# Attention with a routed expert layer on one core: fewer routers ahead of the attention loop, one router or one expert beside single quads, no rotated projections

**Trace summary.** One profiled execution on the slowest core, in us unless ns is written; L12 is line 12 of the kernel. 1 busy time (PEld: TensorE's weight loads), 2 busy tenths in 40 slices (PEclk: granted clock), 3 DMA queues, 4 the chain that ended last, 5 costly groups with the idle time before them and its releaser, 6 DMA issues.

```text
span 528.7 us, 9662 instructions
## 1 busy us (share of the span) xinstructions
PE 462.8 (88%) x3385; PEld 256.3 (48%) x3385; DVE 362.3 (69%) x850; ACT 273.0 (52%) x519; POOL 263.7 (50%) x471
## 2 busy tenths in 40 slices
PE   3949996967999899789999999999999799998685
PEld 1324444533454455345555654675467446654333
DVE  3985857996587758867876678657864766585511
ACT  2523751253466545745665457445765556554451
POOL 4611200122689988879424672367337643655230
PEclk9988996796699979979999999999999999999688
DMA  5397600011342532354453466446554554432650
GB/s 159 100 270 199 159 16 0 2 46 48 113 121 66 162 93 97 117 147 125 126 164 89 87 150 179 118 87 151 154 149 85 147 137 111 81 85 52 159 162 21
DMA packets 63608, 59.92 MB, mean 113 GB/s; under 512 B 10240, under 2 KB 51892, under 8 KB 63560
## 3 DMA queue, kind: packets, MB, share of 16 engines
q1 hardware_dynamic: 55744, 55.55, 37.8%
q0 software_dynamic: 6656, 3.38, 5.0%
q10 hardware_dynamic: 1160, 0.37, 0.3%
HBM read 35.16 MB, written 26.90 MB: 117 GB/s over the span
## 4 chain that ended last, share of the span: by engine, by line
PE 58%; DVE 18%; issue 8%; ACT 7%; POOL 6%; DMA 2%; SPq 1%; POOLq 0%; DVEq 0%; ACTq 0%
PE bank L1040 14%; PE bank L1007 8%; DVE rmax L504 8%; PE bank L1028 7%; PE bank L1087 6%; PE bank L1080 5%; PE bank L963 4%; POOL ffn_rows L760 4%; PE bank L988 4%; PE bank L1009 3%; ACT probs L879 3%; PE bank L1061 2%; ACT hid L863 2%; POOL probs L772 1%; PE bank L972 1%
## 5 line engine op out<-in xcount | busy, mean ns | idle before, releaser
L504 DVE TENSOR_REDUCE rmax<-bank 128x1 f32<-128x384 f32 (+3 forms) x352 | 213.8, 636 | 106.3 <-PE bank L1009 104.4
L879 ACT ACTIVATE probs<-bank 128x512 f32<-128x512 f32 x320 | 184.2, 601 | 174.7 <-PE bank L1028 174.2
L772 POOL TENSOR_SCALAR_AFFINE_SELECT probs<-probs 128x256 f32<-128x256 f32 (+1 forms) x320 | 126.3, 492 | 181.6 <-ACT probs L879 179.4
L1007 PE MATMUL bank<-K,Q 72*128 72x512 bf16 (+3 forms) x512 | 142.5, 318 | 7.5 <-DVE rmax L504 7.5
L1028 PE MATMUL bank<-Q,K 74*128 74x512 bf16 (+3 forms) x512 | 126.8, 310 | 6.7 <-ACT probs L879 4.7
L1009 PE MATMUL bank<-maskb,identb 128*128 128x128 bf16 x512 | 103.7, 229 | 0.0
L1040 PE MATMUL bank<-probs,vaug 128*32 128x512 f32 (+3 forms) x1024 | 86.7, 485 | 6.1 <-POOL probs L772 6.1
L1028 PEld LDWEIGHTS bank<-Q,K 74*128 74x128 bf16 x512 | 45.0, 101 | 64.7 <-issue 30.8
L744 POOL DMA_INDIRECT slot_rows<-xrow,slot x64 | 63.5, 992 | 11.7 <-issue 11.7
L1007 PEld LDWEIGHTS bank<-K,Q 72*128 72x128 bf16 x512 | 51.9, 101 | 32.1 <-DVE rmax L504 16.6
L1040 PEld LDWEIGHTS bank<-probs,vaug 128*32 128x32 f32 x1024 | 32.8, 119 | 62.9 <-issue 43.9
(11 more groups left out here) (118 smaller groups left out, 409.7 us busy)
## 6 DMA issues: line engine op xcount, KB each, us to landing
Q<-q_dram SPq DMA_DIRECT2D x32, 288.0 KB
K<-k_dram SPq DMA_DIRECT2D x96, 96.0 KB
o_dram<-osb SPq DMA_DIRECT2D x28, 256.0 KB
q_dram<-parts SPq DMA_DIRECT2D x8, 384.0 KB
k_dram<-parts SPq DMA_DIRECT2D x24, 128.0 KB
ffn_rows<-probs SPq DMA_DIRECT2D x9, 256.0 KB, 4.9
slot_rows<-probs SPq DMA_DIRECT2D x8, 264.0 KB, 6.4
dsp<-slot_rows SPq DMA_DIRECT2D x8, 264.0 KB, 4.5
```

The lines of the kernel that those rows point to most:

```text
L504: v.tensor_reduce(rmax[:, j % 2, :].rearrange("p (h t) -> p h t", t=TS)[:, heads[0]:heads[-1] + 1, qt], bank_a[n % 3][:, 0:len(heads) * ke ...
L772: p.affine_select(out=tile, in_=tile, compare_op=ALU.is_ge, fill=0.0, base=0, pattern=pattern, channel_multiplier=-1).then_inc(s["probs_ma ...
L879: a.activation(probs[:, j % 2, u * 512:(u + 1) * 512], bank_b[u % 2][:], ACT.Exp, scale=SCALE).then_inc(s["exp_done"], 1)
L1007: t.matmul(bank[:, i * keys:(i + 1) * keys], Q[0:MROW, j, h, qt * P:(qt + 1) * P], K[0:MROW, j, h, 0:keys], start=True, stop=False)
```

**Starting point.**

| what | value |
|---|---|
| median time of three runs | 531.3 us (527.84 to 533.13) |
| profiled execution, its own time | 530.42 us |
| its span | 528.7 us |
| busy: TensorE, VectorE, ScalarE, GpSimd | 462.8, 362.3, 273.0, 263.7 us |
| last chain: PE, DVE, ACT, POOL | 58%, 18%, 7%, 6% |
| evictions of attention outputs (one in each quad, in the quad after) | 32, from 129.5 to 520.6 us |
| evictions from 182 to 230 us; from 243 to 300 us | 4; 4 |
| granted TensorE clock, 80 to 100 and 120 to 140 us | 0.58, 0.59 |

**Computes.**

```python
x = L0_attn_x                                  # (8, 512, 128)
xn = _layernorm(x, axis=-1)
x = x + attn(xn, Wq, Wk, Wv, Wo) + ffn(xn, rw1, rb1, rw2, rb2, ew1, eb1, ew2, eb2)

def attn(x, Wq, Wk, Wv, Wo):                   # 16 heads of 8
    q, k, v = x @ Wq, x @ Wk, x @ Wv
    q, k = _apply_rope(q), _apply_rope(k)      # t * cos + t_rot * sin, t_rot = pairs (-odd, even)
    scores = where(causal, q @ k.T / sqrt(8), -inf)
    return (softmax(scores) @ v) @ Wo

def ffn(x, ...):                               # 8 experts, top 2, capacity 512, hidden 512
    logits = relu(x @ rw1 + rb1) @ rw2 + rb2
    vals, ids = top_k(logits, 2); probs = softmax(vals)
    pos = running count of the tokens of each expert; keep = pos < 512
    disp[e, pos] += x * keep
    h = relu(disp @ ew1 + eb1); eo = h @ ew2 + eb2
    y = sum over the 2 choices of eo[ids, pos] * probs * keep
```

**Change tried.** The first three routers run ahead of the loop, and the other five beside quads 0 to 4, one in each. The top-two choice is made once for all eight sequences, in quads 5 and 6, and the slots follow in quad 7. The scatters go from quad 8 to quad 17. The eight experts go one to a quad, in quads 18 to 25 (transposition at unit 4, hidden layer at units 6 to 9, result at units 1 to 3 of the next quad). The DRAM tables are zeroed during quads 0 to 3 and no longer ahead of the loop. The rotated projection is gone: ScalarE copies the product with its two halves of partitions exchanged, GpSimd multiplies the copy by the signed sine table and, in the loop, adds it to the product with the cosine. Values of a sequence are projected one sequence earlier; projections take the bank of the attention outputs where a quad has a router or an expert.

```diff
+    ROUTED_FIRST = 3
+    ROUTERS = {(0, 0): 3, (0, 1): 4, (0, 2): 5, (0, 3): 6, (1, 0): 7}
+    EXPERTS = {(4, 2): 0, (4, 3): 1, (5, 0): 2, (5, 1): 3, (5, 2): 4, (5, 3): 5, (6, 0): 6, (6, 1): 7}
+    TURN_MAX, RESULTS, SIDE_TURN, HIDDEN, WEIGH = 2, (1, 2, 3), 4, (6, 7, 8, 9), 6
+    EVICT_O = 7
...
-    SCATTER_FROM = 2 * NU - 2
-
-    FFN_AT = [(2, 0), (2, 2), (2, 4), (2, 8), (3, 0), (3, 2), (3, 4), (3, 6)]
-    SPREAD = EXPERT_FROM * QUADS * NU - SCATTER_FROM
+    SCATTER_FROM, SCATTER_TO = NU * (QUADS * 2 + 0), NU * (QUADS * 4 + 1) + 4
...
+                    if later((b, j)) in EXPERTS:
+                        load_expert(EXPERTS[later((b, j))])
+                    if b == 0:
+                        for z in range(6 * j, min(6 * j + 6, E + B + 1)):
+                            if z < E:
+                                zero_slots(z)
+                            else:
+                                zero_ffn(z - E)
...
+            def ropes(b, w, bank):
+
+                i = 2 * b + w
+                dve.wait_ge(s["proj_ready"], i + 1)
+                at_least(dve, s["part3"], i - 1)
+                if b == 0 and w == 0:
+                    dve.wait_ge(s["table_loaded"], 32)
+                v.tensor_tensor(rope[:, 2 * w, :], bank[:], cosT[:], ALU.mult).then_inc(s["rope_mul"], 1)
+
+            def rope_total(b, w):
+
+                i = 2 * b + w
+                dve.wait_ge(s["rope_mul"], i + 1)
+                dve.wait_ge(s["sin_mul"], i + 1)
+                v.tensor_tensor(rope[:, 2 * w, :], rope[:, 2 * w, :], rope[:, 2 * w + 1, :], ALU.add).then_inc(s["rope_sum"], 1)
...
+            def turn_parts(b, w):
+
+                i = 2 * b + w
+                pool.wait_ge(s["swapped"], i + 1)
+                if i == 0:
+                    pool.wait_ge(s["table_loaded"], 32)
+                p.tensor_tensor(rope[:, 2 * w + 1, :], rope[:, 2 * w + 1, :], sinT[:], ALU.mult).then_inc(s["sin_mul"], 1)
+
+            def rope_total(b, w):
+
+                i = 2 * b + w
+                pool.wait_ge(s["rope_mul"], i + 1)
+                pool.wait_ge(s["sin_mul"], i + 1)
+                p.tensor_tensor(rope[:, 2 * w, :], rope[:, 2 * w, :], rope[:, 2 * w + 1, :], ALU.add).then_inc(s["rope_sum"], 1)
...
+                        if SCATTER_FROM <= n < SCATTER_TO:
+                            m, steps = n - SCATTER_FROM, SCATTER_TO - SCATTER_FROM
+                            for i in range(len(SCATTERS) * m // steps, len(SCATTERS) * (m + 1) // steps):
                                 scatter(i)
...
+                        if was in EXPERTS and u == 7:
+                            expert_back(EXPERTS[was])
...
+            def swap(b, w, bank):
+
+
+                i = 2 * b + w
+                act.wait_ge(s["rope_mul"], i + 1)
+                at_least(act, s["rope_sum"], i - 1)
+                half = P // 2
+                a.copy(rope[0:half, 2 * w + 1, :], bank[half:P, :])
+                a.copy(rope[half:P, 2 * w + 1, :], bank[0:half, :]).then_inc(s["swapped"], 1)
...
+            def side(b, j, u):
+
+
+                was, now = earlier((b, j)), (b, j)
+                maxima = min(QUADS * b + j + 2, QUADS * B)
+                if was in ROUTERS:
+                    if u == RESULTS[0]:
+                        pe.wait_ge(s["hid_relu"], HJ * ROUTERS[was] + HJ)
+                        router_out(ROUTERS[was], bank_proj)
+                    if u == RESULTS[2]:
+                        sum_logits(ROUTERS[was])
+                if was in EXPERTS and u in RESULTS:
+                    if u == RESULTS[0]:
+                        expert_result(EXPERTS[was], 3)
+                    expert_result(EXPERTS[was], RESULTS.index(u))
+                if u == SIDE_TURN and now in ROUTERS:
+                    pe.wait_ge(s["negm_ready"], maxima)
+                    turn_xn(ROUTERS[now], bank_misc)
+                if u == SIDE_TURN and now in EXPERTS:
+                    pe.wait_ge(s["negm_ready"], maxima)
+                    expert_turn(EXPERTS[now])
+                if u in HIDDEN:
+                    h = HIDDEN.index(u)
+                    if now in ROUTERS:
+                        if h == 0:
+                            pe.wait_ge(s["lg_kept"], ROUTERS[now])
+                            pe.wait_ge(s["swapped"], 2 * (b + 2) + min(j, 2))
+                        router_hidden(ROUTERS[now], h, (bank_proj, bank_misc)[h % 2])
+                    if now in EXPERTS:
+                        if h == 0:
+                            pe.wait_ge(s["counts_copied"], 1)
+                            at_least(pe, s["v_copied"], b + 1)
+                            at_least(pe, s["res_added"], b - 1)
+                            pe.wait_ge(s["swapped"], min(2 * (b + 2) + min(j, 2), 2 * B))
+                        expert_hidden(EXPERTS[now], h)
 
...
@@ -1112,59 +1237,86 @@
                                     scores_a(b, j + 2, a)
                                 elif not last:
                                     scores_a(b + 1, j - 2, a)
-                        if prep is not None and j == 0 and u in PROJECTS_AT:
-                            i = PROJECTS_AT.index(u)
-                            project(prep, i // 2, i % 2)
-                        if has_experts(b) and j in (2, 3) and u in (1, 2, 3):
-                            if u == 1:
-                                expert_result(e + j - 2, j - 2, 3)
...
-            pe.wait_ge(s["rope_mul"], 8)
+
+            pe.wait_ge(s["ident_loaded"], 16)
+            pe.wait_ge(s["bias_loaded"], 32)
+            t.transpose(bank_misc[:, 0:HJ * (E + 1)], bias_rows[:], ident[0:HJ * (E + 1), 0:HJ * (E + 1)]).then_inc(s["biases_ready"], 1)
+            turn_xn(0, bank_a[0])
+            pe.wait_ge(s["turned_weights"], 2)
+            project(0, 0, bank_a[1])
+            project(0, 1, bank_a[2])
+            turn_xn(1, bank_a[0])
+            pe.wait_ge(s["router_loaded"], 16 * 4)
+            for h in range(HJ):
+                router_hidden(0, h, bank_b[h % 2])
+            for w in range(2):
+                pe.wait_ge(s["rope_mul"], w + 1)
+                pe.wait_ge(s["swapped"], w + 1)
+                project(1, w, bank_a[1 + w])
+            router_out(0, bank_o)
+            pe.wait_ge(s["attn_loaded"], 16 * 3)
+            pe.wait_ge(s["biases_copied"], 1)
+            project_v(0, bank_misc)
+            turn_xn(2, bank_a[0])
+            sum_logits(0)
+            for h in range(HJ):
+                router_hidden(1, h, bank_b[h % 2])
+            router_out(1, bank_o)
+            pe.wait_ge(s["xnT_copied"], ROUTED_FIRST)
+            pe.wait_ge(s["rope_mul"], 4)
+            pe.wait_ge(s["swapped"], 4)
             pe.wait_ge(s["masks_cast"], 2)
             for a in range(3):
                 scores_a(0, 0, a)
-            sum_logits(B - 1)
+            sum_logits(1)
+            for h in range(HJ):
+                router_hidden(2, h, bank_b[h % 2])
+                scores_a(0, 0, 3 + h)
+            router_out(2, bank_o)
+            for a in range(7, NA):
+                scores_a(0, 0, a)
+            sum_logits(2)
...
```

More of the change, by code:

```diff
@@ L133, in build @@
         dspT = lgT
-        lg = [sb(f"lg{i}", [P, TS * E]) for i in range(4)]
-        top = [sb(f"top{i}", [P, TS]) for i in range(3)]
+        top = [sb(f"top{i}", [P, NT]) for i in range(3)]
         hot = [sb(f"hot{k}", [P, NT * E]) for k in range(2)]
@@ L140, in build @@
         before = sb("before", [P, NT * E])
+        logits, equal, ranked, others = within, totals, before, picked
         gap = sb("gap", [P, NT])
@@ L186, in build @@
             s[name] = sem(name)
+        x_loaded = [sem(f"x_loaded{b}") for b in range(B)]
         slot_loaded = [sem(f"slot_loaded{j}") for j in range(QUADS)]
@@ L198, in prepared, with project_bank, project_at @@
             return b + 2 if b + 2 < B else None
-        def has_experts(b):
-            return EXPERT_FROM <= b < B - 1
         def is_last(b):
             return b == B - 1
+        def project_bank(b, j):
+            return bank_proj if alone((b, j)) and b < B else bank_o
+        def project_at(b, j):
+            return 5 if alone((b, j)) else 2
         @block.sync
@@ L349, in body @@
[L349 to L361, removed]
+                for j in range(QUADS):
+                    if j == 0 and b > 0:
+                        next_slot(b - 1, 3)
+                    if j > 0 and not last:
+                        next_slot(b, j - 1)
+                    if j < 2 and b > 0:
+                        store_o(b - 1, j + 2)
+                    if j > 1 and not last:
+                        store_o(b, j - 2)
+                    if j == 2 and b > 0:
+                        store_recip(b - 1)
+                    if j < 3:
+                        load_max(b, j + 1)
+                    elif not last:
+                        load_max(b + 1, 0)
+                    if j == 1 and b > 0:
+                        load_o(b - 1)
```

(193 more changed lines are left out.)

601 lines of the change are left out of this document (243 added, 358 removed).

**After the run.** Change in run time: +0.85%.

The changed kernel takes 535.33 us (median of 14 runs, 532.57 to 537.2), the kernel before 530.83 us beside it: a ratio of 1.0085, 95% interval 1.0057 to 1.0113. It is 0.85% slower, where 518 us had been forecast. The profiled execution has a span of 534.2 us.

A forecast was written before the change was run, and what follows sets the result against it. TensorE was taken to bound the kernel wherever experts run, but not four scatter quads or the stretch ahead of the loop. 531 - 36 + 20 - 8 + 6 + 2 = 515, plus 3 for new waits: 518 us, 501 to 538.

The forecast's parts named there:

- the price of the quads that hold neither a router nor an expert: In the loop: quads left alone fall back on VectorE, GpSimd and the exponentials, 10.5 to 12 us; unbalance costs 6 us.
- the routing at nothing: Top-two steps leave the stretch ahead of the loop; the sum has no term for them in the loop.
- the rotary work as a gain of 6 us: Loop: twelve rotated projections go, -8 us, only where TensorE bounds; ScalarE copies and GpSimd operations give back 2.
- stays about as long: Scatter quads: GpSimd carries the scatters in nine quads in place of ten, so the stretch keeps about its length.
- loop start (62): Ahead of the loop: five routers, top-two steps and table zeroing leave; start at 62 us from 98.5, 36 sooner.
- five router quads (80): In the loop: five quads get a router, about 16 us each against their present 12, TensorE-bound, +20 us.
- eight expert quads (144): In the loop: eight full quads of about 18 us stand together; an expert costs 8.6 us of TensorE.
- the strongest rival named: Full quads expose chains, 1.5 us in each of 13, 20 us; loop starts at 72 us: 548 us; slower: 0.16.

**Why the prediction was wrong.**

**The step that failed** is the price of the quads that hold neither a router nor an expert: 10.5 to 12 us each, with the routing at nothing, with the rotary work as a gain of 6 us (8 saved, 2 given back), and with a scatter stretch that "stays about as long". From 518 us take its own loop start (62), five router quads (80) and eight expert quads (144), the last six quads and the tail as measured (78), and the 1.7 us that lie outside the span: about 152 us are left for quads 5 to 17, 11.7 us each. They took 180.3 us, 28 more. All other stretches together came 10 us shorter than forecast, and the changed kernel took 535.33 us, 17 above the forecast. The kernel before did the same thirteen quads in 164.2 us, with two and a half of its experts in them.

**Main cause: GpSimd in quads 8 to 17.** The forecast took the scatter stretch as unchanged; ten scatter quads took 117.0 us before and 134.0 us after. GpSimd's list fills it: 117 us busy and 11 us between scatters, 14 us of that by eleven of the new rotary operations at 1.27 us. With the rotary work of the loop on VectorE (ScalarE's copies stayed) the stretch took 121.0 us and the kernel 526.85 us; with the rotated projection put back, so that GpSimd has no rotary work, 120.1 us and 524.35 us. Both kernels are 1.5% faster than the changed one and about 0.6% faster than the kernel before, so this work alone turned a small gain into a loss; it is 13 to 14 of the 28 us. Taking the scatters out gave the changed kernel 14 us and the kernel before 4 us. The Trainium skill, "GPSIMD Engine Reference", section 3.1, gives 1.96 times VectorE's time for an addition of two tensors with N = 2048. The trace shows 1.27 us against 0.69 us, 1.8 times, for 128 x 512 elements in single precision, so it agrees in direction and nearly in size.

**Second cause: TensorE's clock behind short stalls.** Routers fill quads 0 to 4 and experts quads 18 to 25; quads 5 to 17 have little to cover a late VectorE or GpSimd. TensorE stalled there for 1.1 to 4.8 us, and eight times the granted clock fell to half (1.2 GHz) for 3 to 10 us: 61 us in all, against 15 us in the same quads before. That this costs time was shown in the kernel without its scatters, where quads 8 to 17 still took 121 us with GpSimd busy for only 52 us: 38 idle products put into the stalls made it 20 us faster (519.23 to 499.42 us), and those quads fell to 104 us. In the changed kernel itself the filling wasn't tried, and GpSimd's list hides most of this loss in quads 8 to 17: it would hold them at 128 of their 134 us. At most 6 us there and 10 us in quads 5 to 7 (half of their 20 us at half clock) could come back, an estimate from these rows.

**Third cause: the routing in quads 5 to 7.** The forecast took the top-two steps off the time ahead of the loop and priced them at nothing in the loop. Quads 5 to 7 took 46.3 us for 34.2, with GpSimd busy for only 15 of them. The steps are short, 0.2 to 1.0 us, but they stand on VectorE ahead of the maxima that TensorE waits for: the stall in quad 6 was 2.8 us, and 10 us at half clock came with it. Leaving the routing out of the kernel without scatters took about 9 us off the whole (its ratio to the kernel before fell from 0.9817 to 0.9642, two executions each, so the size is rough), and 6.6 us off these quads. How much of the rest is VectorE's other work is not shown.

**Point by point.**
- The loop's start: forecast 36 us sooner, measured 41.4 (57.1 us in place of 98.5). Right, and a little too small.
- Five quads with a router at 16 us: measured 78.2 / 5 = 15.6 us. Right; the increase was 11 us and not 20, because the quads before took 67.3 us and not 60, 23 us of it at half clock.
- Eight quads with an expert at 18 us: measured 140.6 / 8 = 17.6 us. Right. They took 29.6 us more than before for four more experts, less than those experts' 34 us on TensorE. Full quads weren't the danger: the strongest rival named, chains that full quads expose, would have cost 20 us, and TensorE's waits for an expert's transposed rows are 3.1 us in all.
- "Quads left alone at 10.5 to 12 us": the quads took 15.4 us with routing and 13.4 us with scatters. At full clock and without scatters such a quad took 10.4 us, so the price by the engines' work was fair. It left out the added work on GpSimd and VectorE, and the clock that a TensorE with short stalls is granted, though rows of before showed 0.89 and 0.58 where TensorE had waits.
- The rotary work, a gain of 6 us by the forecast, was a loss of about 8 us. The twelve products in the loop are worth more on TensorE than the forecast said (1.07 us each and 13 us in all, since it took one of two records for a product), but seven of the twelve would stand in quads that hold neither a router nor an expert, where putting them back cost nothing, and they were paid for with 28 operations of 1.27 us on GpSimd and 32 copies on ScalarE. Those 14 us are most of the distance between forecast and result.

The Trainium skill, "TensorE: Matmul & The Clock Gate", section "A second HAM failure mode: psum-queue depth-cycling", tells of a kernel in which TensorE idles briefly and often enough for its clock to swing between its two levels. By that the trace agrees: the clock fell nine times between 135 and 330 us, at stalls of 1 to 5 us. The Trainium skill, on the same page, "Part 1: The HAM clock gate", puts the slow ramp at a kernel's start under 1% of a typical kernel's time. Falls in mid-kernel cost more here: filling the stalls was worth 3.6% of the time before (0.9817 to 0.9453).

**What to carry to other kernels.**

When work is gathered into some stages to fill them, price the stages it leaves as well: an engine that had enough to do there to cover its waits may stall for one or two microseconds, lose half its clock behind that, and then be "busy" and slow. Read busy shares together with the granted clock, and compare the time of the same products; where a short stall can't be taken away, cheap idle products in it are a test of this, and here, in the kernel without scatters, they returned 20 us. Taking work off the engine that limits the whole is no gain in a stretch where another engine, here GpSimd with its scatters, has to take it over: add up that engine's list for the stretch first.

**What the runs showed of the hardware.**

In the kernel without scatters a stall of 0.8 us was followed by 7 us at half clock, in a stretch where TensorE was busy for 112 of 121 us; in the quads filled with routers or experts the mean clock was 0.97 to 1.00. A stall alone isn't enough: in the kernel before, one of 2.1 us at 422 us had no fall behind it, nor had four of 1.1 to 1.8 us in the kernel with the rotated projection put back. What decides between them no run here shows. More work on TensorE (38 products of about 0.3 us) shortened the kernel by 20 us. And a busy share can hide the clock: in the scatter quads, at 120 to 121 us, TensorE was busy 112 us at a clock of 0.85 in one kernel and 103 us at 0.97 in another, which did more (855 and 868 records).
